# How the B and C rows of a selective scan reach all partitions: by DMA from a stored copy in place of TensorE

### What is the reference?

```python
def _mamba_block(x, p):
    xn = _rmsnorm(x, p['norm_w'])
    xz = xn @ p['Win']
    xp, z = jnp.split(xz, 2, axis=-1)
    xc = jax.nn.silu(_causal_depthwise_conv(xp, p['conv_w'], p['conv_b']))
    dbc = xc @ p['Wx']
    dt, Bm, Cm = jnp.split(dbc, [DT_RANK, DT_RANK + D_STATE], axis=-1)
    delta = jax.nn.softplus(dt @ p['Wdt'] + p['bdt'])
    A = -jnp.exp(p['A_log'])
    y = _selective_scan(xc, delta, A, Bm, Cm, p['Dp'])   # + u * Dp
    y = y * jax.nn.silu(z)
    return x + y @ p['Wblk']

# inside _selective_scan, for each token
dA = jnp.exp(d_t[:, :, None] * A)
h = dA * h + (d_t * u_t)[:, :, None] * b_t[:, None, :]
y = jnp.einsum('bdn,bn->bd', h, c_t)
```

### What does the change do?

The bf16 split and the selector matmuls are gone. ScalarE copies the 96 result rows (step size, B, C) once to SBUF; a DMA stores the 32 rows of B and C to DRAM; then, for each step, two DMAs read one row and write it to all 128 partitions of a ring of four SBUF buffers each. C is used from there by GpSimd. B is copied by ScalarE into one of two PSUM banks, which VectorE reads. The room for the B buffers comes from the decay ring, which goes from six to four. The loads of later layers' weights move: `early` is issued by ScalarE, the others between the row loads. The bf16 selector stays in a smaller form for another block.

```diff
-DA_RING, H_RING, G_RING, CS_RING, EXP_AHEAD = 6, 4, 8, 4, 3
+DA_RING, H_RING, G_RING, ROW_RING, BB_RING, EXP_AHEAD = 4, 4, 8, 4, 2, 3
...
 PE_AT = {"skip": 2, "out": 3, "ms": 5, "conv0": 6, "conv1": 7, "z0": 8, "z1": 8, "xproj": 9, "dt0": 11, "dt1": 12}
-ACT_AT = {"square": 4, "rstd": 5, "conv0": 7, "silu": 8, "split": 10, "mid": 11, "softplus": 13}
-VEC_AT = {"gated": 2, "resid": 4, "xn": 6, "bc_res": 11, "bc_lo": 12}
+ACT_AT = {"square": 4, "rstd": 5, "conv0": 7, "silu": 8, "rows": 10, "softplus": 13}
+VEC_AT = {"gated": 2, "resid": 4, "xn": 6}
...
-        parts = [sb(f"parts{h}", [96, HALF], BF16) for h in range(2)]
-        bc_sel = sb("bc_sel", [96, BCROWS * P], BF16)
+        RW = [sb(f"rows{h}", [96, HALF]) for h in range(2)]
+        gate_sel = sb("gate_sel", [96, NE * P], BF16)
...
         DA = ffw_flat[:, 0:DA_RING * CH * HALF].rearrange("p (r c t) -> p r c t", r=DA_RING, c=CH)
-        CS = [ffw_flat[:, (DA_RING * CH + k) * HALF:(DA_RING * CH + k + 1) * HALF] for k in range(CS_RING)]
+        BS, CS = ([ffw_flat[:, (DA_RING * CH + r * ROW_RING + k) * HALF:(DA_RING * CH + r * ROW_RING + k + 1) * HALF] for k in range(ROW_RING)]
+                  for r in range(2))
...
         DBU = bank[:, 2:4]
-        BB, CC = bank[:, 4], bank[:, 5]
+        BB = [bank[:, 4 + k] for k in range(BB_RING)]
         WK = [bank[:, 6], bank[:, 7]]
...
-                sp.dma_start(early[:], ins["early"][layer]).then_inc(ld_early, 16)
+            def load_conv(layer):
                 sp.dma_start(wconv[:].rearrange("p a b -> p (a b)"),
...
+            load_conv(0)
...
-            sp.wait_ge(act_prep, act_step(1, "delta1"))
-            load_early(1)
+            def store_rows(s):
+                sp.wait_ge(act_prep, act_step(s, "rows"))
+                sp.dma_start(stored[s % 2], RW[s % 2][DTR:96]).then_inc(rw_stored, 16)
+                sp.wait_ge(rw_stored, 16 * (s + 1))
+
+            def spread_rows(s, n):
+
+                wait(sp, b_ready, T(s, n) - ROW_RING + 1)
+                sp.dma_start(BS[n % ROW_RING], stored[s % 2, n].unsqueeze(0).broadcast_to([P, HALF])).then_inc(bs_ready[n % ROW_RING], 16)
+                wait(sp, g_ready, T(s, n) - ROW_RING + 1)
+                sp.dma_start(CS[n % ROW_RING], stored[s % 2, NST + n].unsqueeze(0).broadcast_to([P, HALF])).then_inc(cs_ready[n % ROW_RING], 16)
+
+            def scan(s, conv_layer=None, late_layer=None):
+
+                store_rows(s)
+                for n in range(NST):
+                    spread_rows(s, n)
+                    if late_layer is not None and n == LATE_AT:
+                        sp.wait_ge(vec_fin, fin_step(s - 1, "resid"))
+                        load_late(late_layer, 1 - s % 2)
+                    if conv_layer is not None and n == CONV_AT:
+                        sp.wait_ge(pe_prep, pe_step(s + 1, "conv1"))
+                        load_conv(conv_layer)
+
+            scan(0, conv_layer=1)
+            scan(1)
...
-            def reload(layer, s):
-
-                early_free = act_step(s + 1, "delta1")
-                late_free = [fin_step(s + h, "resid") for h in range(2)]
-                sp.wait_ge(act_prep, early_free)
-                load_early(layer)
-                for h in range(2):
-                    sp.wait_ge(vec_fin, late_free[h])
-                    load_late(layer, h)
-
-            for i in range(LAYERS1 - 1):
-                reload(i + 2, 2 * i + 2)
+            for i in range(LAYERS1):
+                s = 2 * i + 2
+                scan(s, conv_layer=i + 2 if i + 1 < LAYERS1 else None, late_layer=i + 1 if i else None)
+                scan(s + 1, late_layer=i + 2 if i + 1 < LAYERS1 else None)
...
             def dt(s, h, c):
-                if c == 0:
-                    pe.wait_ge(act_prep, act_step(s, "dt_copy"))
-                else:
-                    pe.wait_ge(vec_prep, vec_step(s, "bc_lo"))
-                mm(WK[1 - c], early[0:DTR, E_WDT + c * P:E_WDT + (c + 1) * P], DTR_T[0:DTR], start=True, stop=True).then_inc(pe_prep, 1)
-
-            def spread_b(s, n, h):
-
-                wait(pe, dbu_ready, 2 * T(s, n))
-                if n == 0:
-                    pe.wait_ge(vec_prep, vec_step(s, "bc_lo"))
-                mm(BB, bc_sel[:, n * P:(n + 1) * P], parts[h][:], start=True, stop=True).then_inc(b_ready, 1)
-
-            def spread_c(s, n, h):
-                wait(pe, cs_ready, T(s, n))
-                mm(CC, bc_sel[:, (NST + n) * P:(NST + n + 1) * P], parts[h][:], start=True, stop=True).then_inc(c_ready, 1)
+                pe.wait_ge(act_prep, act_step(s, "rows"))
+                mm(WK[1 - c], early[0:DTR, E_WDT + c * P:E_WDT + (c + 1) * P], RW[h][0:DTR], start=True, stop=True).then_inc(pe_prep, 1)
...
-            def scan(s, h, layer, fin=False, nxt=None, lead=False, gates=False, kv=False):
+            def scan(s, h, layer, fin=False, nxt=None, gates=False, kv=False):
                 o = 1 - h
-                if lead:
-                    spread_b(s, 0, h)
-                    spread_c(s, 0, h)
                 for n in range(NST):
-                    if n + 1 < NST:
-                        spread_b(s, n + 1, h)
-                        spread_c(s, n + 1, h)
-                    elif nxt is not None:
-                        spread_b(s + 1, 0, o)
-                        spread_c(s + 1, 0, o)
...
+            def copy_rows(s, h):
                 act.wait_ge(pe_prep, pe_step(s, "xproj"))
-                A(parts[h][0:32], WK[0][DTR:96], ACT.Identity).then_inc(act_prep, 1)
-                A(DTR_T[0:DTR], WK[0][0:DTR], ACT.Identity).then_inc(act_prep, 1)
-
-            def bc_mid(s, h):
-                act.wait_ge(vec_prep, vec_step(s, "bc_res"))
-                A(parts[h][32:64], WK[0][DTR:96], ACT.Identity).then_inc(act_prep, 1)
+                A(RW[h][:], WK[0][0:96], ACT.Identity).then_inc(act_prep, 1)
...
-            def copy_c(s, n):
-                act.wait_ge(c_ready, T(s, n) + 1)
-                wait(act, g_ready, T(s, n) - CS_RING + 1)
-                A(CS[n % CS_RING], CC, ACT.Identity).then_inc(cs_ready, 1)
+            def copy_b(s, n):
+
+                act.wait_ge(bs_ready[n % ROW_RING], row_loads(s, n))
+                wait(act, dbu_ready, 2 * (T(s, n) - BB_RING + 1))
+                A(BB[n % BB_RING], BS[n % ROW_RING], ACT.Identity).then_inc(b_ready, 1)
+
+            def load_early(layer, s):
+
+                act.wait_ge(act_prep, act_step(s, "delta1"))
+                nc.scalar.dma_start(early[:], ins["early"][layer]).then_inc(ld_early, 16)
...
-            def scan(s, h, nxt=None, lead=False, gates=False, kv=False):
+            def scan(s, h, nxt=None, lead=False, gates=False, kv=False, reload=None):
                 o = 1 - h
                 if lead:
                     for n in range(EXP_AHEAD):
                         decay(s, n, h)
-                    copy_c(s, 0)
+                    copy_b(s, 0)
+                    copy_b(s, 1)
                 for n in range(NST):
-                    if n + 1 < NST:
-                        copy_c(s, n + 1)
+                    if n + 2 < NST:
+                        copy_b(s, n + 2)
                     elif nxt is not None:
-                        copy_c(s + 1, 0)
+                        copy_b(s + 1, n + 2 - NST)
...
-                        if n == ACT_AT["split"]:
-                            split_bc(s + 1, o)
-                        if n == ACT_AT["mid"]:
-                            bc_mid(s + 1, o)
+                        if n == ACT_AT["rows"]:
+                            copy_rows(s + 1, o)
                         if n == ACT_AT["softplus"]:
                             softplus(s + 1, o)
+                            if reload is not None:
+                                load_early(reload, s + 1)
                     if n + EXP_AHEAD < NST:
                         decay(s, n + EXP_AHEAD, h)
...
-            def bc_res(s, h):
-                vec.wait_ge(act_prep, act_step(s, "bc_hi"))
-                V.tensor_tensor(WK[0][DTR:96], WK[0][DTR:96], parts[h][0:32], ALU.subtract).then_inc(vec_prep, 1)
-
-            def bc_lo(s, h):
-                vec.wait_ge(act_prep, act_step(s, "bc_mid"))
-                V.tensor_tensor(parts[h][64:96], WK[0][DTR:96], parts[h][32:64], ALU.subtract).then_inc(vec_prep, 1)
-
             def mul_b(s, n, h):
                 vec.wait_ge(b_ready, T(s, n) + 1)
                     vec.wait_ge(du_ready, s + 1)
                 for c in range(CH):
                     wait(vec, scan_done, 2 * T(s, n) - 1 + c)
-                    V.tensor_tensor(DBU[:, c], DU[h][:, c], BB, ALU.mult).then_inc(dbu_ready, 1)
+                    V.tensor_tensor(DBU[:, c], DU[h][:, c], BB[n % BB_RING], ALU.mult).then_inc(dbu_ready, 1)
...
-                pool.wait_ge(cs_ready, T(s, n) + 1)
+                pool.wait_ge(cs_ready[n % ROW_RING], row_loads(s, n))
                 wait(pool, ysum_done, T(s, n) - G_RING + 1)
```

(56 more changed lines are left out.)

### What did one profiled run look like?

The page is one execution under the profiler, slowest core; times in us unless marked ns, Lnnn a source line. Parts: engine busy times, 40 slices in busy tenths (PEclk is TensorE's granted clock), DMA queues, the critical chain, the costliest instruction groups (busy, mean ns, idle before and its releaser), DMA issues.

```text
span 1042.3 us, 8297 instructions
## 1 busy us (share of the span) xinstructions
PE 903.0 (87%) x2650; PEld 395.8 (38%) x2650; DVE 721.4 (69%) x898; ACT 552.9 (53%) x882; POOL 418.1 (40%) x185
## 2 busy tenths in 40 slices
PE   6598877997999588898988999898897879899997
PEld 2133222444583133333333333333332326544443
DVE  0799965443322789999899998999997946343122
ACT  2777343001133777576767757676673934344444
POOL 1557534000000467766576666757666630000000
PEclk9799879998899699999999999999998999899999
DMA  7001000500000001000010000000000040000000
GB/s 239 0 1 40 0 1 0 206 1 11 0 1 0 0 1 40 11 0 11 0 41 11 0 11 26 25 0 1 10 1 0 1 161 2 2 0 1 0 1 20
DMA packets 5707, 22.83 MB, mean 22 GB/s; under 512 B 1152, under 2 KB 1280, under 8 KB 4800
## 3 DMA queue, kind: packets, MB, share of 16 engines
q1 hardware_dynamic: 5664, 22.30, 6.0%
HBM read 21.78 MB, written 0.52 MB: 21 GB/s over the span
## 4 chain that ended last, share of the span: by engine, by line
PE 49%; DVE 27%; issue 14%; ACT 8%; POOL 0%; DMA 0%; SPq 0%; DVEq 0%; ACTq 0%
DVE arena L1216 13%; DVE bank L1209 9%; PE bank L416 6%; PE bank L460 6%; PE bank L763 5%; PE bank L785 5%; PE bank L605 3%; PE bank L600 2%; PE bank L647 2%; PE bank L428 2%; PE bank L821 2%; PE bank L694 1%; PE bank L443 1%; DVE arena L1224 1%; PE bank L480 1%
## 5 line engine op out<-in xcount | busy, mean ns | idle before, releaser
L1216 DVE TENSOR_TENSOR_SCAN arena<-ffw,bank 128x512 f32<-128x512 f32 x320 | 371.9, 1203 | 0.8
L1528 POOL TENSOR_TENSOR arena<-arena,ffw 128x1024 f32<-128x1024 f32 x80 | 188.3, 2353 | 131.2 <-DVE arena L1216 111.8
L1528 POOL TENSOR_TENSOR KE_mid<-arena,ffw 128x1024 f32<-128x1024 f32 x80 | 188.1, 2356 | 104.8 <-DVE arena L1216 96.5
L1209 DVE TENSOR_TENSOR bank<-arena,bank 128x512 f32<-128x512 f32 x320 | 203.4, 681 | 34.9 <-PE bank L443 24.8
L936 ACT ACTIVATE ffw<-arena,negA 128x504 f32<-128x504 f32 x320 | 207.9, 706 | 0.4
L942 ACT ACTIVATE ffw<-bank 128x512 f32<-128x512 f32 x160 | 95.0, 594 | 212.1 <-PE bank L447 210.9
L460 PE MATMUL bank<-KE_mid,const 128*128 128x512 f32 x320 | 154.9, 613 | 4.2 <-POOL KE_mid L1528 4.2
L460 PE MATMUL bank<-arena,const 128*128 128x512 f32 x320 | 153.3, 610 | 0.0
L443 PE MATMUL bank<-parts,bc_sel 96*128 96x512 bf16 x160 | 63.7, 398 | 57.9 <-DVE bank L1209 57.8
L460 PEld LDWEIGHTS bank<-KE_mid,const 128*128 128x128 f32 x320 | 61.9, 198 | 79.3 <-issue 65.8
L460 PEld LDWEIGHTS bank<-arena,const 128*128 128x128 f32 x320 | 61.9, 196 | 70.7 <-issue 64.5
(11 more groups left out here) (195 smaller groups left out, 1025.3 us busy)
## 6 DMA issues: line engine op xcount, KB each, us to landing
ffw<-in_w SPq DMA_DIRECT2D x4, 2048.0 KB, 12.0
wconv<-in_conv_w SPq DMA_DIRECT2D x5, 512.0 KB, 4.3
late<-in_late SPq DMA_DIRECT2D x10, 256.0 KB, 2.6
early<-in_early SPq DMA_DIRECT2D x5, 499.0 KB, 3.5
pio<-in_pin SPq DMA_DIRECT2D x1, 1024.0 KB, 11.6
pio<-in_pout SPq DMA_DIRECT2D x1, 1024.0 KB, 13.6
bc_sel<-in_bc_sel SPq DMA_DIRECT2D x1, 768.0 KB, 10.0
arena<-in_iota SPq DMA_DIRECT2D x1, 640.0 KB, 6.9
```

The source lines that it names most:

```text
L1209: V.tensor_tensor(DBU[:, c], DU[h][:, c], BB, ALU.mult).then_inc(dbu_ready, 1)
L1216: V.tensor_tensor_scan(H[n % H_RING][:, c], DA[:, n % DA_RING, c], DBU[:, c], 0.0, ALU.mult, ALU.add).then_inc(scan_done, 1)
L1528: G_.tensor_tensor(G[n % G_RING], H[n % H_RING], CS[n % CS_RING].unsqueeze(1).broadcast_to([P, CH, HALF]), ALU.mult).then_inc(g_ready, 1)
```

### How fast was the old version?

| | before |
|---|---|
| median of 3 runs | 1042.49 us (1042.09 to 1045.0) |
| the profiled execution: its time, its span | 1044.13 us, 1042.3 us |
| VectorE busy | 721.4 us (69% of the span) |
| TensorE busy | 903.0 us (87%), ends of matmuls modelled |
| ScalarE busy | 552.9 us (53%) |
| GpSimd busy | 418.1 us (40%) |
| spreading B and C on TensorE, 320 matmuls | 63.7 + 62.8 us busy |
| copies of C rows on ScalarE, 160 | 95.0 us busy, 594 ns each |
| products with C on GpSimd, 160 | 376.4 us busy, about 2355 ns each |
| all DMA | 22.83 MB, 22 GB/s over the span |

### What was predicted before the run?

VectorE was taken to bound the ten scan stages; 1042.5 us, less 26.6 us of waits and split, less 5 us of waits elsewhere, plus 5 us for row transfers, gave about 1016 us, between 1000 and 1040.

### What happened to the run time?

The kernel now needs 4.6% less time.

The changed kernel took 994.92 us (median of 4 runs, 994.66 to 996.25) and the kernel before 1042.79 us in the runs beside it: a ratio of 0.954, 95% interval 0.9523 to 0.9557, 47.9 us faster. The profiled executions span 1042.3 us before and 993.0 us after, 49.3 us apart.

A forecast was written before the change was run, and what follows sets the result against it.

The forecast's parts named there:

- VectorE's step of 3.42 us: Middle of a scan stage: a step repeats after 3.42 us, 547 us over 160 steps, left as it is.
- its waits and the split's two instructions: Over 7.8 stages: 13.5 us waiting for B, 4.9 + 4.8 us on the two instructions, 3.4 us waiting ahead of them.
- VectorE bounds the ten scan stages: Ten scan stages: VectorE sets the pace, with two scans and two B products end to end in each step.
- TensorE has slack there: Scan stages: taking 320 matmuls from TensorE is worth only the time for which VectorE waited on them.
- the 21 us of waits ahead of the B product outside the middle stages: Mostly the first two stages: of 21 us, 5 us were estimated to go, the rest being the filling of a stage.
- 26.6 us of waits and split: Over 7.8 stages: VectorE's waits and the bf16 split, 26.6 us, all on the path, were to go.
- 5 us for storing and loading the rows: Stages 0 and 2, before the first product: two transfers of about 2.6 us, partly hidden, add 2.5 us per stage.
- The two B banks: Scan stages: with two banks ScalarE's copy of B can fall two steps behind, about the length of its silu work.
- The slower way: Each step: 512 KB costs 4.3 us instead of 3.42, giving about 1150 us; chance of any slower time 0.18.

### Why was the prediction right on the direction and wrong on the size?

The prediction was 1016 us, between 1000 and 1040; the kernel took 994.9. It forecast 26.5 us and 47.9 came.

The main cause of the measured outcome: the B row that VectorE multiplies with no longer comes from a matmul in TensorE's list, and two banks keep it ahead of need, so VectorE never waits for it inside a scan stage (0.0 us ahead of 250 products, where it waited 13.5 us ahead of 248 products before). The largest single piece, 15.3 of the 49.3 us between the two profiled executions, lies in one stage, the second: there the spread was part of a closed ring through TensorE and ScalarE of 6.89 us a step, of which VectorE worked 4.2. Changing one order in the kernel before, so that ScalarE copies the gates ahead of the C row, cut the ring with every selector matmul (the matmul that spreads a row) in place: that stage fell from 83.2 to 69.1 us, and the kernel from 1045.0 to 1030.5. About 1.7 us of the ring's step is, by an estimate, TensorE's lower clock in it; the order and the clock changed together and were not separated. Whether a second bank alone, with B still spread by TensorE, would have given part of the gain in the other stages was not tested.

Right: VectorE's step of 3.42 us stayed, and its waits and the split's two instructions were the place to look.

Right only in part: that VectorE bounds the ten scan stages and that TensorE has slack there. In the second stage the ring set the step, and in some steps of a middle stage TensorE's own list did, with 3.87 us from one B product to the next.

Wrong, the step that failed: of the 21 us of waits ahead of the B product outside the middle stages, it was estimated that 5 go, the rest being the filling of a stage (the time until its first product). The first two stages gave 4.1 + 15.3 = 19.4 us. Of those 21 us 11.5 were waits for the spread B row, 9.7 of them in the second stage, and they went; only 9.9 were filling. 7.8 us more stood ahead of the gate masks, released by TensorE too, on a row that the prediction did not read, and they went as well. The sum is not exact: the first split's 1.6 us went too, and the masks became 4.2 us longer. The steps of 6.9 us were in the timeline of that stage, and the estimate came from a total.

Mis-sized: 26.6 us of waits and split in the stages from the third on. They gave 5.0 + 24.3 + 2.5 = 31.8 us. Besides its listed idle, a break costs VectorE the overlap of two neighbours, which may be part of the rest: a pair of products takes 1.26 us in a run without breaks and 1.29 behind a wait, and where nothing is waited for it starts 0.08 us before the end of the instruction ahead.

Wrong in its parts: the waits and the split were added as if each were worth its own time. Without the split alone (B and C rounded to bf16, the selector's size kept) the kernel before came down by only 0.66%, to 1037.4 us, 0.5 us in each of the fourth to ninth stages, because in some steps TensorE then went from selector to selector in 3.87 us without a gap. With the split put back into the changed kernel it took 1017.4 us, 2.2 us in each of those stages. B by DMA with two banks but with the split gives 1.9 us there; only the two together give 4.1.

Too high: 5 us for storing and loading the rows at the start of two stages. The two fillings grew by 1.1 and 0.7 us, about as much as they differ between two kernels in which that code is the same (the first filling was 33.4 us before and 32.5 with the order changed). The store of a stage's rows took 2.9 us and the load of one row 3.5, longer than the 2.6 that was assumed. The split that is gone made up for part of it: put back, it lengthened the fillings by 1.9 and 1.7 us.

The two B banks were judged as enough to hide ScalarE's silu, and that held: with one bank the kernel took 1012.3 us, with a wait of 2.01 us in each middle stage.

The slower way, 4.3 us for the two row transfers of a step, did not come about: each lands in 3.5 us, but they overlap. From 356 to 390 us, within a stage, DMA moved 178 GB/s at a share of 0.55.

### What carries over to other kernels?

An operand of the limiting engine that is made in the list of an engine with waits of its own inherits those waits, unless a second buffer behind the list covers them: here, with the split gone, the move to another list gave 1.5 us a stage and the second buffer 2.1. Read each stage's own timeline before a total of waits is split up by estimate; a step that is longer than every engine's work in it may be a ring, and one changed order may cut it. What an instruction costs depends on which engine sets the pace of that stretch: 0.5 or 2.2 us here for the same pair of VectorE's.

### What did the runs show of the hardware?

While the ring turned, TensorE's clock was lower. With TensorE idle 1.76 us in each 6.89, the granted clock was 0.74 from 128 to 159 us, between the levels of 1.2 and 2.4 GHz, and 48 matmuls ran in that stretch; with the ring cut it was 0.94, with 64 matmuls. The Trainium skill, page "TensorE: Matmul & The Clock Gate", section "What's actually happening", says that the gate passes half or all of the clock by how busy the array has been; the trace agrees, with the higher clock where more matmuls ran. A lower clock needs no ring: in the changed kernel, which has none, it was 0.85 over the same stage, against 0.84 in the kernel before.

VectorE's gate mask, whose operands and result lie in SBUF, took 0.69 us where no GpSimd instruction ran beside it and 1.87 to 1.88 us where a GpSimd product did for 1.3 us or more.

A selector matmul (the one that spreads a row) over 32 rows was not cheaper than one over 96: its own time was the same (399 and 398 ns in the mean), but the f32 instruction behind it started 0.30 us after it rather than 0.22, and the same eight f32 instructions took 3.63 us until the next selector rather than 3.43. Without the split, the kernel before took 0.9934 of its time with the selector over 96 rows and 1.021 with 32. The cause was not tested.

A 256 KB broadcast of one 2 KB row to 128 partitions landed in 3.5 us (median of 320, two of them to a step of 3.42 us), and the means of VectorE's scan (1203 ns) and product (682 ns) stayed as they were. Other loads of the same queue took longer beside them: 3.6 us for 256 KB of weights, 2.6 before.
